# Where two engines split the output weights in a fused attention and feed-forward kernel

**Profiler page.** How to read it: one execution, slowest core, us unless ns; L and a number is a source line. 1 busy time by engine, 2 the same in 40 slices (tenths; PEclk the granted TensorE clock), 3 DMA queues, 4 the chain that set the end, 5 groups by cost and what they waited for, 6 DMA issues and landing times. The chain is left out here.

```text
span 1512.7 us, 19337 instructions
## 1 busy us (share of the span) xinstructions
PE 1479.1 (98%) x6944; PEld 1231.2 (81%) x6944; DVE 1078.6 (71%) x1675; ACT 665.8 (44%) x1026; POOL 323.5 (21%) x380
## 2 busy tenths in 40 slices
PE   9989999999899999999999999999999999999999
PEld 9977878777688888888888888887887888878887
DVE  5547667667578777887778877777776876677664
ACT  5676445445634343343433434335543643363221
POOL 1423323232212322023220232200032024200000
PEclk9999999999899999999999999999999999999999
DMA  9778767666453545246562465515255645475443
GB/s 364 258 262 283 230 203 235 207 230 229 174 179 107 168 162 179 76 99 170 160 179 71 104 166 148 139 56 195 84 188 188 219 126 193 144 289 173 166 166 111
DMA packets 170220, 267.74 MB, mean 177 GB/s; under 512 B 24976, under 2 KB 93712, under 8 KB 167824
## 3 DMA queue, kind: packets, MB, share of 16 engines
q1 hardware_dynamic: 124272, 170.03, 36.9%
q0 software_dynamic: 24064, 79.71, 14.5%
q10 hardware_dynamic: 21792, 16.78, 3.4%
HBM read 169.97 MB, written 96.50 MB: 176 GB/s over the span
## 5 line engine op out<-in xcount | busy, mean ns | idle before, releaser
L992 PE MATMUL ps_o<-v_hi,pt_hi 128*128 128x512 f32 x512 | 205.6, 401 | 2.5 <-DVE m_stage L1584 2.5
L992 PE MATMUL ps_s<-m_hi,x_hi 128*128 128x512 f32 x512 | 201.0, 392 | 0.0
L994 PE MATMUL ps_o<-v_hi,pt_lo 128*128 128x512 f32 x512 | 200.1, 391 | 0.0
L994 PE MATMUL ps_s<-m_hi,x_lo 128*128 128x512 f32 x512 | 199.5, 390 | 0.0
L993 PE MATMUL ps_o<-v_lo,pt_hi 128*128 128x512 f32 x512 | 199.5, 390 | 0.0
L993 PE MATMUL ps_s<-m_lo,x_hi 128*128 128x512 f32 x512 | 199.2, 389 | 0.0
L1303 ACT ACTIVATE pt_hi<-ps_t 128x512 fp32r<-128x512 f32 x64 | 38.1, 595 | 252.9 <-PE ps_t L1093 252.9
L1712 DVE TENSOR_TENSOR l_lo<-l_raw,l_hi 128x512 fp32r<-128x512 f32 x168 | 125.1, 789 | 1.1 <-ACT l_hi L1312 1.1
L1648 DVE TENSOR_TENSOR probs<-ps_s,sbias 128x512 f32<-128x512 f32 x64 | 44.1, 689 | 109.8 <-PE ps_s L994 64.7
L992 PE MATMUL ps_o<-r_hi,l_hi 128*128 128x512 f32 x288 | 112.8, 392 | 5.3 <-DVE c_sb L1831 2.0
L1681 DVE SCALAR_TENSOR_TENSOR acc<-ps_o,tanh_g,acc 128x512 f32<-128x512 f32 x128 | 93.0, 745 | 34.5 <-PE ps_o L994 34.4
(11 more groups left out here) (205 smaller groups left out, 3139.1 us busy)
## 6 DMA issues: line engine op xcount, KB each, us to landing
v_scratch<-v_stage POOLq DMA_DIRECT2D x96, 256.0 KB, 4.1
m_scratch<-m_stage POOLq DMA_DIRECT2D x96, 192.0 KB, 5.1
r_raw<-r_scratch SPq DMA_DIRECT2D x18, 1024.0 KB, 8.5
wo_raw<-wo SPq DMA_DIRECT2D x64, 256.0 KB, 3.2
m_raw<-m_scratch SPq DMA_DIRECT2D x64, 256.0 KB
v_raw<-v_scratch SPq DMA_DIRECT2D x16, 1024.0 KB
l_raw<-w SPq DMA_DIRECT2D x64, 256.0 KB, 3.8
wq_ring<-wq_t SPq DMA_DIRECT2D x48, 256.0 KB, 5.4
```

The costliest lines, as they stand in the source:

```text
L992: pe.matmul(ps, w_hi_ap, m_hi_ap, start=first, stop=False, skip_group_check=resumed)
L994: return pe.matmul(ps, w_lo_ap, m_hi_ap, start=False, stop=final, skip_group_check=resumed)
```

**Starting point.**

| what | before |
|---|---|
| median of 3 runs | 1514.17 us |
| profiled execution, its time / its span | 1514.56 us / 1512.7 us |
| TensorE (PE) busy, share of the span | 1479.1 us, 98% |
| VectorE (DVE) / ScalarE (ACT) busy | 1078.6 us (71%) / 665.8 us (44%) |
| TensorE idle between 60 and 420 us | 22.4 us, of it 10.0 for the additions to `acc` (longest 6.9) |
| one high split of a unit on ACT / one low split on DVE (median) | 0.620 us / 0.681 us |
| one V product on TensorE, from start to start (starts at 376.84, 377.52, 378.20) | 0.68 us |
| granted TensorE clock, 402.6 to 411.8 us / 411.8 to 418.0 us | 0.75 / 0.54 |

**Reference program.**

```python
x = x + tanh(g_xattn) * attention(layernorm(x), ctx, Wq, bq, Wkv, bkv, Wo, bo)   # 32 heads, 8 key-value groups
x = x + tanh(g_ffn) * ffn(layernorm(x), w12, b12, w3, b3)                        # silu(x1) * x2, then w3

def attention(query, kv, ...):
    q = (query @ Wq + bq).reshape(B, L, 8, 4, 128)
    k, v = split(kv @ Wkv + bkv)
    scores = einsum('blkgd,bmkd->bkglm', q, k) / sqrt(128)
    o = einsum('bkglm,bmkd->blkgd', softmax(scores), v)
    return o @ Wo + bo
```

**Modification.** It moves instructions and adds or removes none. In the first group of heads, the splits of units 4 and 5 go from behind the M turns of head 6 to behind those of head 5, and units 6 and 7 from head 7 to head 6, on both engines. In the steps with four units in the second row (10 and 11), the splits of these units no longer stand in front of the softmax's second part: on ACT they come after the splits of M, the high probabilities and the exponentials, and on DVE after the low probabilities, the softmax's sums and the additions to `acc` (`accumulate`).

```diff
@@ ScalarE, FIRST @@
-                    if t >= SH - 2 and turn[3] == MC // 2 - 1:
-                        for unit in wo_units(FIRST)[2 * t - 8:2 * t - 6]:
+                    if SH - 3 <= t < SH - 1 and turn[3] == MC // 2 - 1:
+                        for unit in wo_units(FIRST)[2 * t - 6:2 * t - 4]:
                             split_wo_hi(unit)
@@ ScalarE, steps @@
                 ahead = t == T - 1 and i + 1 < NI
-                for unit in wo_units(WOVEN.get((n, 1), ())):
+                units = wo_units(WOVEN.get((n, 1), ()))
+                long_row = len(units) > WO_RING // 2
+                for unit in units if not long_row else ():
                     split_wo_hi(unit)
...
                 if ahead:
                     split_m_hi(i + 1, 3)
+                for unit in units if long_row else ():
+                    split_wo_hi(unit)
                 if token_step(n):
                     tokens_hi(*token_step(n))
                 products_out(WOVEN.get((n, 1), ()))
@@ VectorE, FIRST @@
-                    if turn[2] >= SH - 2 and turn[3] == MC // 2 - 1:
-                        for unit in wo_units(FIRST)[2 * turn[2] - 8:2 * turn[2] - 6]:
+                    if SH - 3 <= turn[2] < SH - 1 and turn[3] == MC // 2 - 1:
+                        for unit in wo_units(FIRST)[2 * turn[2] - 6:2 * turn[2] - 4]:
                             split_wo_lo(unit)
@@ VectorE, steps @@
                 products_out(WOVEN.get((n, 0), ()))
-                for unit in wo_units(WOVEN.get((n, 1), ())):
+                units = wo_units(WOVEN.get((n, 1), ()))
+                long_row = len(units) > WO_RING // 2
+                for unit in units if not long_row else ():
                     split_wo_lo(unit)
...
                 if n >= 2:
                     accumulate(n - 2, 0)
                     accumulate(n - 2, 1)
+                for unit in units if long_row else ():
+                    split_wo_lo(unit)
                 products_out(WOVEN.get((n, 1), ()))
```

**Forecast.** TensorE, busy 98% of the span, was taken as the bound, so only its idle time and lower-clock time count. Terms: -3.0 + 1.7 - 3.1 = -4.4 us, giving 1509.8 us, range 1507.4 to 1513.0.

**Effect.** New time over old: 0.9966, so close to no change.

The changed kernel takes 1509.5 us (median of 7 runs, 1508.4 to 1510.16) against 1514.17 us; the ratio is 0.9966 (95% interval 0.9955 to 0.9977), so it is faster by 0.34%. The profiled execution has a span of 1507.2 us against 1512.7 us. TensorE's idle time between 60 and 420 us goes from 22.4 to 18.0 us.

What follows compares the result with a forecast made beforehand.

Steps and rivals of the forecast that it cites:

- First heads: First group of heads: both TensorE waits of 1.80 us go, 3.6 us; ScalarE's delayed taking out of products returns 0.6: -3.0 us.
- Step 10: Second row's low splits stand behind the second addition; TensorE wants the first unit at 376.84, starts about 378.5: +1.7 us.
- the old end of that addition: VectorE's second addition before the second row's low splits, taken to end at 376.27 + 1.52 = 377.79 us.
- Step 11: ScalarE's splits of M and the additions TensorE awaits come 5.8 us sooner; -3.1 us put in.
- at the full clock: Second row at 407.4, its eight products taking 5.5 us at 0.68 each, next step at 412.9 instead of 417.94: -5.0 us.
- with the clock fallen: TensorE still idles some 4.7 us, the clock falls again and 2.7 us are lost: -2.3, held the likelier by a little.
- The chain: ScalarE's splits of M at 397.34 instead of 403.14, additions at 406.0 instead of 411.81, TensorE's second row at 407.4.
- The clock: Behind TensorE's remaining idle time of some 4.7 us the clock falls again, costing 2.7 us; held the likelier by a little.

**Why the prediction was right in its sum, and where its parts were off.**

The forecast was 1509.8 us with a range of 1507.4 to 1513.0; measured were 1509.5 us. The main cause of the gain is that TensorE, which is busy 98% of the span, idles less at two places: 3.0 us are won in the first heads, where two waits of 1.80 us went, and 2.7 us in step 11, where one of 6.94 us became one of 4.40, less 1.7 us that step 10 lost.

**First heads: forecast -3.0 us, measured -2.96** (25.56 to 22.60 us from the first V product to the first scores). With this part of the change alone the kernel took 1510.66 us against 1513.38 us, ratio 0.9980 (0.9972 to 0.9989), so what is won there lasts. The two waits of 1.80 us went, and 0.57 us came back where I had allowed 0.6. The reason I gave for that, that ScalarE is nearly full, was not what made this wait: ScalarE stood still for 1.52 us in front of a split placed ahead of its load, and took products out of their banks late. Over the kernels with this order TensorE's wait follows that stand: 0.27 us behind 1.21, 0.45 behind 1.40, 0.60 behind 1.54.

**Step 10: forecast +1.7 us, measured +1.71** (14.33 to 16.04 us from the attention to the next scores). Here the old order cost nothing, since the splits were done before TensorE wanted them. Behind the second addition they can't be: that addition needs the end of the attention, and TensorE wants the first unit at that very moment. It waits 1.49 us. The forecast kept the old end of that addition without saying why, though less work stood ahead of it; this held because the addition waits for TensorE, with VectorE idle for 1.97 us. With step 10 put back and the rest of the change kept, the stretch took 14.33 us again; the kernel took 1507.41 us, ratio 0.9962 (0.9949 to 0.9976), which the times alone do not tell from the whole change.

**Step 11: forecast -3.1 us, a mean of -5.0 at the full clock and -2.3 with the clock fallen; measured -2.75** (32.33 to 29.58 us), with the clock fallen. A mean of two cases is the size of neither, and -3.1 gives the fallen clock 0.7 of the weight where the words called it likelier by a little; the case that came was under-sized by 0.45 us. Single executions differ by more: with step 11's order left as it was and only the first heads changed, the step took 31.57 us instead of 32.33. The chain was as forecast. TensorE's second row was held by VectorE's additions, these by the splits of M, and these by ScalarE, which had four weight splits in front, two of them waiting for loads. Counted from step 11's scores, I had the second row starting at 21.8 us (407.4 less 385.61), and it started at 21.65. The fallen clock cost 2.5 us (the eight products took 7.93 us instead of 5.44), where I had 2.7 from the old wait; with step 10 put back it cost 1.7 behind a wait of the same 4.40 us. Both engines' orders are needed: with ScalarE's alone, VectorE stood 5.14 us for the weight splits in its old place, TensorE again waited 6.89 us for the additions, and the kernel took 1511.73 us, ratio 0.9992 (0.9983 to 1.0000).

**The clock: that it would fall was called a little likelier than not; it fell, and TensorE's idling is the reason.** The changed kernel idles 4.40 us and then runs at 0.51 for 5.1 us. With 18 matmuls more in that wait, whose results nobody reads, the clock stayed at 1.00 and the step took 27.22 us, 2.36 us less. The Trainium skill, "TensorE: Matmul & The Clock Gate", section "What's actually happening", lists two states of the granted clock, half and full, and says that it follows how busy the engine was. The traces agree: stretches at 0.51 and 1.00, and no fall once the wait is filled.

**The sum: forecast -4.4 us; -4.67 between the medians, and -5.5 in the profiled pair.** The three parts make -4.0 us in that pair. The other 1.5 us are 0.68 before the first V product, 0.54 in steps 0 to 9 and 0.28 behind step 12, where nothing was changed. Between the changed kernel and its variants, whose code is the same there, the start alone ranges from 78.74 to 79.47 us, and most of the 0.54 is one wait ahead of step 10's first products, 1.87 us before and 1.25 after, which ranges from 1.25 to 2.24 us in them; so I put these parts down to differences between executions, but no run tests that. That the medians come within 0.3 us of the sum is then in part luck, and the ratio's interval leaves 3.5 to 6.8 us for the gain.

**What was not forecast, and is only partly explained:** the 2.36 us that the filling wins in step 11 are lost again, and more: from step 12's scores on the filled kernel takes 3.95 us longer. As a whole it took 1511.48 us, ratio 0.9987 (0.9978 to 0.9995) against 0.9966 without the filling. In its trace a load of left weights lands late, one VectorE subtraction takes 3.49 us instead of 0.69, and TensorE waits 2.27 us for what follows it. The Trainium skill, "SBUF — State Buffer", section "Who interferes with whom", says that a VectorE instruction with two inputs in SBUF contends with a GpSimd instruction that reads SBUF, and that the order of issue decides which of them is blocked. The trace agrees with the first: the long subtraction lies over two GpSimd subtractions of 1.49 and 1.48 us. It does not bear out the second: by its start the VectorE subtraction was the first, by 0.20 us (0.70 us in the filled kernel with step 10 put back), and yet it was the one held up; GpSimd's starts are rough in these profiles. Without filling the same GpSimd instructions hold two low splits of VectorE, 4.31 us instead of 1.3, and TensorE does not wait. Why the loads come later with the filling stays open.

**What to carry to other kernels.**

Find for each split, copy or load the moment at which its user wants it, and place it behind the work that others wait for only where that moment is later: the same move won 2.7 us in step 11, where the splits stood in front of a chain, and lost 1.7 us in step 10, where they fitted into spare time. An engine that runs in program order must not wait for a load ahead of work that it could do, and where two engines make one operand, their orders have to be moved together. An idle stretch of TensorE can cost half as much again afterwards in clock (2.5 us behind one of 4.40), so price both cases and do not forecast their mean. And judge a filled wait by the time of the whole kernel: the filling won 2.36 us in its step and lost 3.95 behind it.

**What the runs showed of the hardware.**

How far an idle stretch lowers the clock is not to be read from its length alone in these traces: waits of 1.49 and 1.80 us left it at full speed, waits of 2.24, 2.39, 4.40 and 6.94 us did not, and of two waits at the same place in the feed-forward part, 2.27 and 2.26 us long, the first was followed by a fallen clock (0.66) and the second was not (1.00). Two waits of 4.40 us at the same place cost 2.5 us in clock in one execution and 1.7 in another. And a subtraction of VectorE on two SBUF operands went from 0.69 to 3.49 and 3.98 us beside GpSimd's. TensorE paid for it only where the loads ahead had come late; elsewhere GpSimd's work fell on two low splits, which took 4.31 us instead of 1.3 at no cost to TensorE.
